# Gated linear attention with a mixture of experts: gate and second norm on other engines, new orders of work, other limits on transfers and buffers

## The edit

The gate's product with its sigmoid goes from DVE, which read it from PSUM, to ACT (the sum with the bias, into SBUF) and POOL (the product); the gate has three buffers, which lie in the experts' slab. The second norm goes from POOL to ACT, as four scaled copies. The lists of PE, ACT, DVE and POOL have another order, in the loop and in the passage; DVE takes the outer product and the scan one step of the loop later, PE the z, q and gate projections one step earlier. The passage has seven batches, the last of one pair; POOL lets two scatters be under way instead of three (in the last batch all), and waits for the normed rows once in four. In the experts the first eight slabs are loaded before the scatters have landed, a record buffer is free without its output store, since the row numbers are copied first, and some waits that others imply are left out. The block ends without the drain of POOL.

```diff
...
         row_buffers = sb("row_buffers", [P, 10 * W4])
-        xn, vt, gate, og, xp = (carve(row_buffers, 2 * W4 * i, [P, 2, W4]) for i in range(5))
+        xn, vt, _, og, xp = (carve(row_buffers, 2 * W4 * i, [P, 2, W4]) for i in range(5))
+
+        gate = carve(slab[:, :, :].rearrange("p a b -> p (a b)"), 0, [P, 3, W4])
...
-        BATCHES = ((0, 2), (2, 5), (5, 8), (8, 11), (11, 14), (14, 16))
-
-
-        LATE_T2 = {14: 5, 15: 14}
+        BATCHES = ((0, 2), (2, 5), (5, 8), (8, 11), (11, 13), (13, 15), (15, 16))
+
+
+        LATE_T2 = {14: 4, 15: 10}
...
-        TURNS = [3] * (len(BATCHES) - 1) + [1]
+        TURNS = [2] * (len(BATCHES) - 1) + [1]
...
-                    pe.wait_ge(gate_ready, PAIRS)
+                    pe.wait_ge(sig_exped, PAIRS)
+                    pe.wait_ge(gate_summed, PAIRS)
...
-                    pool.wait_ge(ln3_norm, 4 * BATCHES[q][0] + g + 1)
+                    if g % 4 == 0:
+                        pool.wait_ge(ln3_norm, 4 * BATCHES[q][0] + g + 4)
                     if g >= TURNS[q] > 1:
-                        pool.wait_ge(scattered[q][g % TURNS[q]], 16 * (g // TURNS[q]))
+                        pool.wait_ge(scattered[q][g % 2], 16 * (g // 2))
...
+        c_id = over_x([P, SLOTS_C]).bitcast(I32)
...
+            def bring_slab(k):
+                first = nc.s_assert_within(ahead[k][1], 0, (E - 1) * P,
+                                           skip_runtime_bounds_check_because="VectorE held it to its range")
+                sp.dma_start(slab[:, k % SLOTS_C, :],
+                             a["slabs"][bass.ds(first, P), :]).then_inc(slab_ld[k % SLOTS_C], 16)
...
+            for k in range(0, SLOTS_C, 2):
+                rows_and_firsts(k)
+                for j in (k, k + 1):
+                    bring_slab(j)
             for q in range(len(BATCHES)):
                 all_scattered(sp, q)
...
                     wait_items(sp, xw_done, k, SLOTS_C)
                     wait_items(sp, xb_done, k, SLOTS_C)
-                    stored_before(sp, k % SLOTS_C, k // SLOTS_C)
...
+                        rows_and_firsts(k)
+                    row = ahead[k][0]
                     sp.dma_start(rc[:, k % SLOTS_C, :], regions[bass.ds(row, P), :]).then_inc(rc_ld[k % SLOTS_C], 16)
-                    sp.dma_start(slab[:, k % SLOTS_C, :],
-                                 a["slabs"][bass.ds(first, P), :]).then_inc(slab_ld[k % SLOTS_C], 16)
+                    if k >= SLOTS_C:
+                        bring_slab(k)
...
-                    wait_items(pe, relu_act, item, 2)
-                    wait_items(pe, relu_dve, item, 2)
...
+                    pool.tensor_copy(c_id[:, q:q + 1], rc[:, q, D + 1:REC].bitcast(I32))
                     pool.tensor_tensor(xb[:, q, :], rc[:, q, 0:D], eb2[:, bass.ds(e, D)], ALU.add).then_inc(xb_done, 1)
...
-                        out=out, out_offset=bass.IndirectOffsetOnAxis(ap=rc[:, q, D + 1:REC].bitcast(U32), axis=0),
+                        out=out, out_offset=bass.IndirectOffsetOnAxis(ap=c_id[:, q:q + 1].bitcast(U32), axis=0),
...
-        block = ctx.enter_context(nc.Block())
+        block = ctx.enter_context(nc.Block(no_gpsimd_drain=True))
...
-                need(pe, gate_ready, i)
+                need(pe, sig_exped, i)
+                need(pe, gate_summed, i)
...
-                if k == 2:
+                if k == 1:
                     fold_ffn()
+                if on(3):
+                    sum_keys(k - 3, 0)
                 if on(5):
                     transpose_second(k - 5)
                 if on(3):
                     sum_keys(k - 3, 1)
                 if on(1):
-                    project_g(k - 1)
+                    project_k(k - 1)
+                if on(0):
+                    transpose_x(k)
                 if on(3):
                     sum_squares(k - 3)
                 if on(0):
-                    transpose_x(k)
-                if on(1):
-                    project_zq(k - 1)
-                if on(1):
-                    project_k(k - 1)
+                    project_v(k)
                 if on(0):
-                    project_v(k)
+                    project_zq(k)
+                if on(0):
+                    project_g(k)
                 if on(3):
                     output_product(k - 3)
-                if on(2):
-                    sum_keys(k - 2, 0)
-
-
...
+            def gate_sum(i):
+                act.wait_ge(g_done, i + 1)
+                need(act, o_scaled, i - 2)
+                for w in range(HALVES):
+                    ins = act.activation(gate[:, i % 3, w * T:(w + 1) * T], bank[3][:, w * T:(w + 1) * T], ACT.Identity,
+                                         bias=bias[:, B_G + w:B_G + w + 1])
+                ins.then_inc(gate_summed, 1)
+
+            def norm_second(i):
+                act.wait_ge(ln2_rstd, i + 1)
+                need(act, t2_done, i)
+                for g in range(4):
+                    ins = act.activation(xn2[:, g * P:(g + 1) * P], xp[:, i % 2, g * P:(g + 1) * P], ACT.Copy,
+                                         scale=rs2[:, i % 2, g:g + 1])
+                ins.then_inc(ln2_norm, 1)
...
-                    sig_of(k - 2)
-                if on(0):
+                    z_log_of(k - 2)
+                if on(4):
+                    squares(k - 4)
+                if on(2):
+                    evacuate_q(k - 2)
+                if on(1):
+                    evacuate_ht(k - 1)
+                if on(4):
+                    rstd_heads(k - 4)
+                if on(2):
+                    sig_exp_of(k - 2)
+                if on(1):
+                    evacuate_v(k - 1)
+                if k in (1, 2):
                     rstd_first(k)
                 if on(2):
                     decay_of(k - 2)
                 if on(5):
-                    evacuate_h2t(k - 5)
-                if on(3):
-                    squares(k - 3)
-                if on(3):
-                    rstd_heads(k - 3)
-                if on(0):
-                    evacuate_ht(k)
+                    rstd_second(k - 5)
+                if on(1):
+                    gate_sum(k - 1)
                 if on(1):
                     z_abs_of(k - 1)
+                if on(5):
+                    norm_second(k - 5)
+                if k not in (1, 2):
+                    rstd_first(k)
+                if on(2):
+                    sig_log_of(k - 2)
                 if on(1):
                     z_exp_of(k - 1)
-                if on(0):
-                    evacuate_v(k)
-                if on(4):
-                    rstd_second(k - 4)
-                if on(1):
-                    sig_exp_of(k - 1)
-                if on(1):
-                    evacuate_q(k - 1)
-                if on(1):
-                    sig_log_of(k - 1)
-                if on(1):
-                    z_log_of(k - 1)
-
-
+                if on(5):
+                    evacuate_h2t(k - 5)
+                if on(2):
+                    sig_of(k - 2)
+
...
+                dve.wait_ge(q_sb, i + 1)
                 need(dve, decay_ready, i)
                 dve.scalar_tensor_tensor(z_log[:, :], bank[2][:, 0:T], bz_neg[:, :], z_abs[:, :], ALU.min,
                                          ALU.subtract).then_inc(z_sum, 1)
-
-            def gate_of(i):
-                s = i % 2
-                dve.wait_ge(sig_ready, i + 1)
-                need(dve, o_scaled, i - 1)
-                for w in range(HALVES):
-                    ins = dve.scalar_tensor_tensor(gate[:, s, w * T:(w + 1) * T], bank[3][:, w * T:(w + 1) * T],
-                                                   bias[:, B_G + w:B_G + w + 1], g_sig[:, w * T:(w + 1) * T], ALU.add,
-                                                   ALU.mult)
-                ins.then_inc(gate_ready, 1)
...
+                if k == 2:
+                    var_first(k)
                 if on(5):
-                    var_second(k - 5)
-                if on(0):
+                    norm_heads(k - 5)
+                if on(3):
+                    outer_product(k - 3)
+                if on(5):
+                    residual(k - 5)
+                if on(3):
+                    scan(k - 3)
+                if on(2):
+                    log_sigmoid(k - 2)
+                if on(5):
+                    stats_second(k - 5)
+                if k != 2:
                     var_first(k)
                 if k == 0:
                     copy_projections()
...
-                    outer_product(k - 2)
-                if on(4):
-                    residual(k - 4)
-                if on(2):
-                    log_sigmoid(k - 2)
-                if on(2):
-                    gate_of(k - 2)
-                if on(4):
-                    stats_second(k - 4)
-                if on(2):
-                    scan(k - 2)
-
-
-            var_second(11)
+                if on(5):
+                    var_second(k - 5)
...
-            def norm_second(i):
```

(209 more changed lines are left out.)

110 lines of the change are left out of this document (39 added, 71 removed).

## What the kernel has to compute

```python
import jax, jax.numpy as jnp

def attn(x, ln_w, ln_b, Wq, Wk, Wv, gk_w1, gk_w2, gk_b2, Wg, rms_w, Wo, W1, b1, W2, b2):
    # x (32, 256, 128): 32 sequences of 256 tokens; 16 heads, DK = 4, DV = 8
    h = _ln(x, ln_w, ln_b)
    q, k = (h @ Wq).reshape(B, T, 16, 4), (h @ Wk).reshape(B, T, 16, 4)
    v = (h @ Wv).reshape(B, T, 16, 8)
    gk = jax.nn.log_sigmoid(h @ gk_w1 @ gk_w2 + gk_b2) / 16
    # S[t] = exp(gk[t])[..., None] * S[t-1] + k[t][..., None] * v[t][..., None, :];  o[t] = q[t] . S[t]
    o = _gla(q * 4 ** -0.5, k, v, gk.reshape(B, T, 16, 4))
    g = (h @ Wg).reshape(B, T, 16, 8)
    o = _rms(o, rms_w) * (g * jax.nn.sigmoid(g))
    x = x + o.reshape(B, T, 128) @ Wo
    return x + jax.nn.gelu(_ln(x, ln_w, ln_b) @ W1 + b1, approximate=False) @ W2 + b2

def experts(x, gate_w, gate_b, w1, b1, w2, b2):
    # 8 experts, hidden size 512, two chosen for each token; the last expert chosen gives the row
    scores = jax.nn.softmax(x @ gate_w + gate_b, axis=-1)
    s, i = jax.lax.top_k(scores, 2)
    wf = jnp.einsum('bske,bsk->bse', jax.nn.one_hot(i, 8), s).reshape(-1, 8)
    xf, out = x.reshape(-1, 128), 0
    for e in range(8):
        wi = wf[:, e:e + 1]
        y = jax.nn.relu(xf * wi @ w1[e] + b1[e]) @ w2[e] + b2[e]
        out = jnp.where(wi > 0, y, out)
    return out.reshape(x.shape)

x = _layernorm(x + attn(x, ...))
x = _layernorm(x + experts(x, ...))
```

## Baseline

| quantity | before |
|---|---|
| median of 3 runs | 511.17 us (511.1 to 513.42) |
| profiled execution, its own time | 511.38 us |
| its span | 509.5 us |
| busy share PE, DVE, ACT, POOL | 83%, 74%, 62%, 65% |
| one pair of the attention loop (POOL's first norm, line 1626, starts at 111.27 and for the next pair at 123.34) | 12.07 us |
| first and last scatter of records start | 251.14 and 333.26 us |
| first expert matmul | 339.55 us |
| last expert matmul starts | 494.82 us |
| last output scatter starts | 499.65 us |

### One profiled run, no edit

The page is one execution under the profiler, slowest core; times in us unless marked ns, Lnnn a source line. Parts: engine busy times, 40 slices in busy tenths (PEclk is TensorE's granted clock), DMA queues, the critical chain, the costliest instruction groups (busy, mean ns, idle before and its releaser), DMA issues.

```text
span 509.5 us, 10924 instructions
## 1 busy us (share of the span) xinstructions
PE 424.7 (83%) x2754; PEld 337.1 (66%) x2754; DVE 379.2 (74%) x1208; ACT 317.8 (62%) x882; POOL 332.0 (65%) x322
## 2 busy tenths in 40 slices
PE   5579999999999978899999974039999999999980
PEld 3246666666566646588687753029999899998870
DVE  4399999999999977756878776606777777787770
ACT  2446666666666663858788876016677666776650
POOL 0136788888888885963376777734666666766652
PEclk9979999999999998999999987559999999999996
DMA  5657576555555443240011111344666666767640
GB/s 151 150 143 172 124 160 142 126 128 124 125 124 125 115 112 82 68 140 1 12 53 49 54 53 54 94 136 133 183 173 183 178 181 192 187 183 190 185 110 2
DMA packets 44667, 62.41 MB, mean 122 GB/s; under 512 B 6702, under 2 KB 30129, under 8 KB 42560
## 3 DMA queue, kind: packets, MB, share of 16 engines
q1 hardware_dynamic: 40000, 52.92, 41.5%
q0 software_dynamic: 4320, 8.47, 4.8%
q10 hardware_dynamic: 288, 0.34, 0.3%
HBM read 48.45 MB, written 13.71 MB: 122 GB/s over the span
## 4 chain that ended last, share of the span: by engine, by line
POOL 25%; PE 23%; issue 20%; DMA 16%; DVE 8%; ACT 3%; POOLq 1%; SPq 1%; DVEq 0%; ACTq 0%
POOL states L1641 12%; DMA out_rows<-x_sb 6%; DMA x_sb<-expert_regions 6%; PE bank L705 4%; PE bank L375 4%; POOL row_buffers L1626 3%; PE bank L689 3%; PE bank L351 3%; POOL x_sb L1654 3%; POOL xn L1632 2%; DMA slab<-in_slabs 2%; PE bank L969 2%; PE bank L994 2%; POOL out_rows L834 2%; POOL expert_regions L568 1%
## 5 line engine op out<-in xcount | busy, mean ns | idle before, releaser
L834 POOL DMA_INDIRECT out_rows<-x_sb x71 | 70.8, 997 | 52.5 <-DVE x_sb L808 22.4
L1641 POOL TENSOR_TENSOR states<-states,queries 128x1024 f32<-128x1024 f32 x32 | 75.4, 2362 | 10.2 <-DVE states L1471 10.2
L689 PE MATMUL bank<-x_sb,slab 128*128 128x128 f32 x568 | 78.6, 282 | 2.9 <-DMA slab<-in_slabs 2.4
L705 PE MATMUL bank<-ew,x_sb 128*128 x568 | 80.1, 285 | 0.1
L568 POOL DMA_INDIRECT expert_regions<-row_buffers,row_i x64 | 62.0, 968 | 21.3 <-DMA expert_regions<-row_buffers,row_i 8.4
L689 PEld LDWEIGHTS bank<-x_sb,slab 128*128 128x128 f32 x568 | 70.8, 196 | 5.4 <-DMA slab<-in_slabs 3.3
L1471 DVE TENSOR_TENSOR_SCAN states<-bank,kv 128x512 f32<-128x512 f32 x64 | 72.8, 1200 | 0.4 <-issue 0.2
L705 PEld LDWEIGHTS bank<-ew,x_sb 128*128 128x128 f32 x568 | 69.7, 193 | 2.6 <-issue 0.3
L969 PE MATMUL bank<-states,con 128*128 128x256 f32 x256 | 61.7, 385 | 10.1 <-POOL states L1641 8.9
L969 PEld LDWEIGHTS bank<-states,con 128*128 128x128 f32 x256 | 47.5, 190 | 21.4 <-POOL states L1641 12.8
L789 DVE TENSOR_SCALAR x_sb<-bank,slab 128x128 f32<-128x128 f32 x142 | 42.9, 346 | 18.8 <-PE bank L689 18.6
(11 more groups left out here) (186 smaller groups left out, 864.5 us busy)
## 6 DMA issues: line engine op xcount, KB each, us to landing
slab<-in_slabs SPq DMA_DIRECT2D x71, 258.0 KB, 2.9
kv<-values_by_head SPq DMA_DIRECT2D x32, 512.0 KB, 5.7
x_sb<-expert_regions SPq DMA_DIRECT2D x71, 65.0 KB, 2.1
x_sb<-in_x SPq DMA_DIRECT2D x32, 128.0 KB, 6.1
values_by_head<-row_buffers SPq DMA_DIRECT2D x16, 256.0 KB, 2.1
out_rows<-x_sb POOLq DMA_INDIRECT x71
expert_regions<-row_buffers,row_i POOLq DMA_INDIRECT x64, 2.3
expert_regions<-pad_record SPq DMA_DIRECT2D x9, 65.0 KB, 2.0
```

Of the source, the lines that this page charges most:

```text
L689: ins = pe.matmul(bank[2 + 2 * (c // 2) + s][:, (c % 2) * P:(c % 2 + 1) * P], slab[:, q, c * P:(c + 1) * P], c_xwt[:, s, :], start=True, s ...
L705: ins = pe.matmul(bank[6 + s][:, 0:D], c_ht[:, s, c * P:(c + 1) * P], ew2[:, bass.ds(e * HC + c * D, D)], start=(c == 0), stop=(c == HC - 1))
L834: pool.indirect_dma_start(out=out, out_offset=bass.IndirectOffsetOnAxis(ap=rc[:, q, D + 1:REC].bitcast(U32), axis=0), in_=c_y[:, q, :], in ...
L1641: pool.tensor_tensor(half, half, queries[:, s, :].unsqueeze(1).to_broadcast([P, VL, T]), ALU.mult).then_inc(q_applied, 1)
```

## Measured

The edit saved 3.5% of the run time.

| quantity | before | changed |
|---|---|---|
| median of 4 runs | 512.26 us (511.1 to 513.42) | 494.94 us (491.3 to 496.38) |
| ratio to before | | 0.9651, 95% interval 0.9586 to 0.9716 |
| span of the profiled execution | 509.5 us | 491.9 us |
| last scale of the heads on POOL starts | 229.45 us | 218.53 us |
| first and last scatter of records start | 251.14 and 333.26 us | 240.94 and 335.00 us |

The kernel became 17.3 us faster; 496 us was predicted. The marks of the table cut the 17.6 us between the two spans into pieces. The loop ends 10.9 us sooner (229.45 to 218.53) and the first scatter comes 10.2 us sooner. But the train of 64 scatters then takes 94.1 us from first to last start instead of 82.1, so the first expert matmul starts 1.7 us *later* than before. From there to the last output scatter it is 147.8 us instead of 160.1, and from there to the end 2.8 instead of 9.85 us.

A forecast was written before the change was run, and what follows sets the result against it. POOL set the attention loop's 12.07 us period; after the change PE, nearly full, was to hold it near 11.5. Gains of 8 + 2 + 2 + 1 + 2 = 15 us gave 496 us, range 484 to 507.

The forecast's parts named there:

- Loop: Attention loop: the period per pair falls from 12.07 to about 11.5 us, 0.6 us in some 14 pairs, 8 us.
- Lists: Passage that routes rows: the new engine lists start the train of 64 scatters 2 us earlier.
- Scatters: Passage: two under way allow 2.5 us for a landing, which takes 2.3, "just enough"; no loss was priced.
- The way to a slower kernel that the prediction named: ACT keeps the loop at 12.07 us; 2.8 us landings lengthen some 55 scatters, 8 us; 515 us in all; slower 0.09.
- Experts' start: Before the first expert matmul: slabs brought ahead remove a 2.69 us load, but the record lands little earlier; 2 us.
- Experts: Experts: the freed record buffers give 1 us, as PE is nearly full there.
- End: End of the block: 2 us gained.

## Review

### Why the total was right and the terms were not

**The main cause.** The kernel got faster by 17.3 us through two small parts. A record buffer no longer waits for the output store of the item eight before, which carries nearly all of the experts' way from 160.1 to 147.8 us: with that wait alone put back they took 159.9 us and the kernel 504.75 us, and with this and the missing drain alone on the old kernel they took 149.9 us. And the block ends without POOL's drain, worth 7.1 us; with the drain alone put back the kernel took 501.31 us. With only these two the old kernel took 496.33 us, 14.1 less than the old kernel beside it (510.43); the full change took 494.94. The large part, the attention loop and its lists, gained 10.2 us up to the first scatter, and the train of scatters, held to two under way, lost 11.9 on the way to the last one.

**Loop: 8 us predicted, 10.9 read.** The mechanism was right: POOL set the pace, and its wait for the heads' root was to be filled. In the shorter pairs POOL's idle time for it fell from 1.59 to 0.32 us, and the exchange of the second norm (1.04 us) for the gate's product (1.27 us) went as priced. The sum, 1.59 + 1.04 - 0.32 - 1.27 = 1.04 us, is the fall from 12.07 to 11.04 us in the period. But some pairs took 11.75 us, and from the first to the twelfth scale of the heads the time fell from 131.9 to 124.4 us: 7.5 us, close to the 8 predicted. What held the longer pairs was not followed up. The rest of the 10.9 us is another term: 4.6 us came in the last four pairs (55.2 us before, 50.5 now), of which one took 17.8 us before, and 1.3 us were lost at the start. This is read from the two traces; no run had the loop alone. In the four runs that change one other thing in the new kernel, the last scale of the heads started at 219.6 to 221.1 us instead of 218.5, so 1 to 3 us of this term vary from one execution to the next.

**Lists: 2 us predicted before the scatters, 0.7 lost there.** Between POOL's last scale of the heads and the first scatter it was 21.7 us before and 22.4 us now. The 4.6 us of the last four pairs may be the new lists' gain; which reordering brought them was not told apart.

**Scatters: "just enough" predicted, 11.9 us lost.** This is the step that failed on the losing side. The prediction set a landing of 2.3 us against the 2 x 1.27 = 2.54 us that two under way leave, and called that enough. A median landing fits; but 2.28 us and 0.27 us from landing to the next issue is already 2.55 us, and every landing above stops the train; POOL's waits for landings grew from 8.4 to 18.3 us. With three under way in all but one of the limited batches the train went from 94.1 to 83.5 us, those waits to 4.4 us and the kernel from 494.94 to 488.04 us. The slow landings towards the end of the train (4.17 us beside the padding records, 4.53 us beside the first slabs) add to it under the limit of two; with three under way one beside the slabs still cost 2.8 us, as it was the last. The way to a slower kernel that the prediction named, landings that make each scatter a little longer, had this mechanism and, at 8 us, most of its size.

The Trainium skill's page "DMA: Bandwidth & Descriptors" (Anatomy of one DMA) gives a transfer from GpSimd a fixed cost of some 2.0 us whatever its size; the landings of 2.28 to 2.42 us here are in line with it.

**Experts' start: 2 us predicted, none seen.** From last scatter to first expert matmul it was 6.29 and is 6.28 us. The slab's load did leave the chain, but the record, which it ran beside, took its place.

**Experts: 1 us predicted, 12.3 measured.** This is the step that failed on the winning side: "PE is nearly full there" was read from its busy time, 58.19 of 60 us. In the same stretch it ran 476 matmuls, and 517 after. The trace of before had the answer in two other views: the chain alternated between stores and loads, and SP waited 55.4 us for stores.

The Trainium skill's page "Perfetto Trace Analysis" (Per-engine timelines, Tensor Engine Instruction) says that the profiler estimates the end of a TensorE instruction and does not observe it; the rows are in line with it, as 9% more matmuls (517 against 476) stand beside 3% more busy time.

**End: 2 us predicted, 7.1 measured.** The term was right in kind and mis-sized: the 2 us stood on no row. In the trace of before the tail from the last output scatter to the end of the span is 9.85 us, and 7.3 us of it are SP's wait at the closing barrier.

So the terms 8 + 2 + 0 + 2 + 1 + 2 were 10.9 - 0.7 - 11.9 + 0 + 12.3 + 7.1 in the traces. Their sum is 17.7 us, against 15 predicted and 17.6 between the spans. The total came out right by luck: a loss and two gains that were not foreseen nearly balanced.

Open stays what the loop and its lists are worth alone, and what the slabs ahead are worth. When they were moved behind the scatters all eight came ahead of the first record, which then waited: 14.0 us from the last scatter to the first matmul, and 499.62 us in all.

### What to carry to other kernels

Where an engine looks full, count its instructions in a stretch and ask what the queues that feed it wait for: a ring of buffers that waits for output stores shows there, and freeing a buffer may take only the copy of one small field. A limit on transfers under way that a median landing just fits is too low; leave room for the slow landings, above all where other loads begin at the same time. Look into the tail behind the last useful instruction before anything else, since it is paid in full.

### What the runs showed of the hardware

POOL's drain at the end of a block took 10.5 us with indirect transfers before it, from 498.7 us on in the kernel before:

```profile
...
L144 POOLq DRAIN  x1: 10533/10533/10533, 498.7 to 498.7; - x1
...
```

All but some 3 us of it lay behind the last output scatter's landing, where nothing else ran: SP waited 7.3 us for it in both kernels that have it, and 0.2 us in those that have not.

A scatter of 65 KB landed after 2.3 us in the median of every run. Single ones took up to 4.1 us in the kernel before, where no slab was loaded at that time. Beside eight slab loads of 258 KB they took up to 5.1 us in the changed kernel and 5.5 us in the one with the drain put back.
